# Attention: the transposes of the row maxima stand one score unit later

**Profiler page.** How to read it: one execution, slowest core, us unless ns; L and a number is a source line. 1 busy time by engine, 2 the same in 40 slices (tenths; PEclk the granted TensorE clock), 3 DMA queues, 4 the chain that set the end, 5 groups by cost and what they waited for, 6 DMA issues and landing times. The chain is left out here.

```text
span 1043.1 us, 22638 instructions
## 1 busy us (share of the span) xinstructions
PE 862.9 (83%) x8503; PEld 611.2 (59%) x8503; DVE 605.0 (58%) x2052; ACT 459.4 (44%) x1082; POOL 288.2 (28%) x538
## 2 busy tenths in 40 slices
PE   6874914899968999998999889969889999987884
PEld 3542913777746666657886345534466666576462
DVE  1874695465547878746343634450278878475264
ACT  2573511000003666663232876463246766655054
POOL 0770311355532333330001300000023333340635
PEclk9996556655557999999788999878879999998788
DMA  5055453513210263002000000000000000092461
GB/s 124 1 116 115 123 176 119 108 38 81 55 37 2 50 177 63 2 2 91 1 1 23 6 0 1 1 0 1 1 1 2 2 3 2 2 237 84 173 255 49
DMA packets 54437, 60.48 MB, mean 58 GB/s; under 512 B 9050, under 2 KB 40248, under 8 KB 54073
## 3 DMA queue, kind: packets, MB, share of 16 engines
q1 hardware_dynamic: 43976, 44.31, 15.8%
q10 hardware_dynamic: 7488, 6.85, 2.5%
q0 software_dynamic: 2864, 7.89, 2.2%
HBM read 29.75 MB, written 25.99 MB: 53 GB/s over the span
## 5 line engine op out<-in xcount | busy, mean ns | idle before, releaser
L837 DVE CUSTOM_DVE_ANT_0 l_masked_scores<-psum,mask_q_rows 128x128 bf16<-128x128 f32 (+3 forms) x512 | 220.0, 488 | 60.2 <-PE psum L776 60.2
L854 ACT ACTIVATE l_probs<-psum 128x512 f32<-128x512 f32 (+1 forms) x384 | 171.7, 530 | 75.9 <-PE psum L762 75.8
L868 POOL TENSOR_SCALAR_AFFINE_SELECT l_probs<-l_probs 128x256 f32<-128x256 f32 x256 | 101.5, 409 | 358.1 <-ACT l_probs L854 352.8
L776 PE MATMUL psum<-kb_heads,q_heads 32*128 32x384 f32 (+3 forms) x512 | 93.5, 488 | 10.4 <-DVE l_neg_max_rows L828 8.7
L776 PE MATMUL psum<-l_k_heads,l_q_heads 32*128 32x384 f32 (+3 forms) x512 | 93.8, 492 | 4.4 <-DVE l_neg_max_rows L828 2.7
L762 PE MATMUL psum<-l_q_and_max,l_k_heads 32*128 32x384 f32 (+3 forms) x512 | 91.6, 462 | 0.0
L762 PE MATMUL psum<-l_q_and_max,kb_heads 32*128 32x384 f32 (+3 forms) x512 | 90.9, 457 | 0.0
L796 PE MATMUL psum<-l_probs,rows_32k 128*32 128x256 f32 (+1 forms) x1536 | 82.5, 347 | 1.1 <-POOL l_probs L868 1.1
L776 PEld LDWEIGHTS psum<-kb_heads,q_heads 32*128 32x128 f32 x512 | 58.9, 197 | 18.0 <-DVE l_neg_max_rows L828 8.9
L641 POOL TENSOR_TENSOR v_new_and_ones<-v_and_k_rows 32x128 f32<-32x128 f32 x128 | 54.9, 446 | 49.1 <-DVE v_and_k_rows L618 45.5
L776 PEld LDWEIGHTS psum<-l_k_heads,l_q_heads 32*128 32x128 f32 x512 | 59.5, 198 | 12.0 <-DVE l_neg_max_rows L837 3.9
(11 more groups left out here) (351 smaller groups left out, 1684.7 us busy)
## 6 DMA issues: line engine op xcount, KB each, us to landing
sorted_scratch<-l1p_zeros SPq DMA_DIRECT2D x23, 257.0 KB, 7.1
gram_scratch<-rows_32k SPq DMA_DIRECT2D x4, 1024.0 KB, 5.2
rows_32k<-v_new_and_ones SPq DMA_DIRECT2D x64, 64.0 KB, 2.6
x_rows<-in_L_attn_x_dram SPq DMA_DIRECT2D x16, 128.0 KB, 6.7
heads_scratch<-rows_32k SPq DMA_DIRECT2D x2, 1024.0 KB, 5.4
heads_scratch<-q_kb_T SPq DMA_DIRECT2D x2, 1024.0 KB, 6.0
inverse_scratch<-block_inv SPq DMA_DIRECT2D x2, 1024.0 KB, 4.0
q_heads<-heads_scratch SPq DMA_DIRECT2D x2, 1024.0 KB, 7.0
```

Source lines behind the costliest of these rows:

```text
L776: mm = nc.tensor.matmul(ps[:, row_bank(G, u, i), o:o + w], QT(b, gq)[r, t * P:(t + 1) * P], KT(b, gq)[r, 0:w], start=True, stop=True)
L837: last = nc.vector.tensor_tensor_reduce(out=junk[:, n % 4, o:o + w], in0=ps[:, row_bank(G, u, i), o:o + w], in1=g.maskq[:, N - w:N], scale ...
L854: nc.scalar.activation(PT[:, G % 2, 2 * (u % 2) + i, o:o + w], ps[:, e_bank(G, u, i), 0:w], ACT.Exp, scale=SCALE).then_inc(x_ok, 1)
L868: last = nc.gpsimd.affine_select(out=d, in_=d, pattern=[[0, 2], [1, P]], compare_op=ALU.is_ge, fill=0.0, base=0, channel_multiplier=-1)
```

**Old kernel.**

| what | value |
|---|---|
| time, median of 3 | 1048.63 us (1046.24 to 1048.93) |
| the profiled execution's own time | 1044.79 us |
| its span | 1043.1 us |
| PE busy | 862.9 us (83%) |
| DVE busy | 605.0 us (58%) |
| ACT busy | 459.4 us (44%) |
| first to last maxima addition (line 843), layer 0 | 318.1 to 457.6 us |
| the same, layer 1 | 759.4 to 899.4 us |
| from 800 to 820 us | PE 18.58 of 20 us, DVE 16.24, ACT 13.25, clock 1.00 |

**Computes.**

```python
# layer 0 (q, k rotated, v from a chunked triangular solve, 4 x 512 rows)
scores = jnp.einsum('bqhd,bkhd->bhqk', q, k) * scale
scores = jnp.where(mask, scores, -jnp.inf)
attn = jax.nn.softmax(scores, axis=-1)
out = jnp.einsum('bhqk,bkhd->bqhd', attn, v).reshape(b, n, d)
# layer 1 (one key head and one value head for all 16 query heads)
scores = jnp.einsum('bqhd,bkd->bhqk', q, k) * scale
scores = jnp.where(causal, scores, jnp.finfo(scores.dtype).min)
attn = jax.nn.softmax(scores, axis=-1)
ctx = jnp.einsum('bhqk,bkd->bqhd', attn, v).reshape(B, S, D)
```

**Modification.**

`maxT(G + 1)` is issued behind the unit with index 4, no longer behind the one with index 3. The second value product stays behind index 3, where nothing now stands between it and the scores. In the order of row banks the maxima now follow the row unit issued with index 4. The two order lists are identities and alter nothing.

```diff
--- before.py
+++ after.py
@@ -672,27 +672,30 @@
 UNITS = 6
 PTW = 1280
 PT_AT = [0, 512, 1024, 896]
+SCORE_ORDER = [0, 1, 2, 3, 4, 5]
+ROW_SEQ = [0, 1, 2, 3, 4, 5]
 PV_TURNS = [(1, 0, 256), (3, 256, 512)]
 LEAD = 9
-MAXT_AT = 3
-PV_NEEDS = [max(u for u in range(UNITS) for kb, _ in KEYS[u // 2] if kb * P < q1) + 1 for _, q0, q1 in PV_TURNS]
+MAXT_AT = 4
+SCORE_POS = {u: i for i, u in enumerate(SCORE_ORDER)}
+PV_NEEDS = [max(SCORE_POS[u] for u in range(UNITS) for kb, _ in KEYS[u // 2] if kb * P < q1) + 1 for _, q0, q1 in PV_TURNS]
 
 
 def row_unit(n):
 
-    return [(n // UNITS, n % UNITS)] if n < UNITS * NGRP else []
-
-
-SCORE_AT, ROW_AT, UNIT_AT = {}, {}, {}
+    return [(n // UNITS, ROW_SEQ[n % UNITS])] if n < UNITS * NGRP else []
+
+
+SCORE_AT, ROW_AT = {}, {}
 for _n in range(LEAD):
     for _i in range(2):
-        ROW_AT[_n // UNITS, _n % UNITS, _i] = len(ROW_AT)
+        ROW_AT[_n // UNITS, ROW_SEQ[_n % UNITS], _i] = len(ROW_AT)
     if _n == UNITS - 1:
         ROW_AT[0, UNITS, 0] = len(ROW_AT)
 for _G in range(NGRP):
     for _k in range(UNITS):
         for _i in range(2):
-            SCORE_AT[_G, _k, _i] = len(SCORE_AT)
+            SCORE_AT[_G, SCORE_ORDER[_k], _i] = len(SCORE_AT)
             for _H, _u in row_unit(LEAD + UNITS * _G + _k):
                 ROW_AT[_H, _u, _i] = len(ROW_AT)
         if _k == MAXT_AT and _G + 1 < NGRP:
@@ -753,7 +756,7 @@
                 if part == 0:
                     if SCORE_AT[G, u, i] >= 4:
                         pe.wait_ge(x_ok, SCORE_AT[G, u, i] - 3)
-                    if u == 0 and i == 0:
+                    if u == SCORE_ORDER[0] and i == 0:
                         pe.wait_ge(row_ok, ROW_AT[G, UNITS, 0] + 1)
                 kb, o = KEYS[u // 2][part]
                 o -= SPAN[u // 2][0]
@@ -768,7 +771,7 @@
                 if part == 0:
                     if ROW_AT[G, u, i] >= 4:
                         pe.wait_ge(row_ok, ROW_AT[G, u, i] - 3)
-                    if streamed and u == 0 and i == 0 and gq == 0:
+                    if streamed and u == ROW_SEQ[0] and i == 0 and gq == 0:
                         pe.wait_ge(g.heads_ld[b], 16 * (5 if b else 6))
                 t, o = ROWS[u][part]
                 w = (t + 1) * P
@@ -778,7 +781,7 @@
                     mm.then_inc(row_ps, 1)
 
             def maxT(G):
-                pe.wait_ge(row_ok, max(ROW_AT[G, UNITS, 0] - 3, ROW_AT[G, UNITS - 1, 1] + 1))
+                pe.wait_ge(row_ok, max(ROW_AT[G, UNITS, 0] - 3, ROW_AT[G, ROW_SEQ[-1], 1] + 1))
                 for t in range(4):
                     last = nc.tensor.transpose(ps[:, row_bank(G, UNITS, 0), t * P:(t + 1) * P], mx[:, G % 2, t, :], g.idf[:, :])
                 last.then_inc(row_ps, 1)
@@ -814,7 +817,7 @@
                     maxT(0)
             for G in range(NGRP):
                 for k in range(UNITS):
-                    step([(G, k)], row_unit(LEAD + UNITS * G + k))
+                    step([(G, SCORE_ORDER[k])], row_unit(LEAD + UNITS * G + k))
                     if k == MAXT_AT and G + 1 < NGRP:
                         maxT(G + 1)
                     for x, turn in enumerate(PV_TURNS):
@@ -847,8 +850,8 @@
             for n, (G, u, i) in enumerate(SCORE_AT):
                 b, gq = G // HG, G % HG
                 if u < UNITS:
-                    act.wait_ge(e_ps, 2 * UNITS * G + 2 * u + i + 1)
-                    if u == 0 and i == 0 and G >= 2:
+                    act.wait_ge(e_ps, 2 * UNITS * G + 2 * SCORE_POS[u] + i + 1)
+                    if u == SCORE_ORDER[0] and i == 0 and G >= 2:
                         act.wait_ge(pv_ok, len(PV_TURNS) * (G - 1))
                     o, w = SPAN[u // 2]
                     nc.scalar.activation(PT[:, G % 2, 2 * (u % 2) + i, o:o + w], ps[:, e_bank(G, u, i), 0:w], ACT.Exp, scale=SCALE).then_inc(x_ok, 1)
@@ -860,7 +863,7 @@
         @block.gpsimd
         def _(pool):
             for G in range(NGRP):
-                for u in range(UNITS):
+                for u in SCORE_ORDER:
                     for part, (kb, o) in enumerate(KEYS[u // 2]):
                         if part == 0:
                             pool.wait_ge(x_ok, SCORE_AT[G, u, 1] + 1)
```

**Predicted.** TensorE was taken to bound the kernel in the attentions. Of 0.71 us a group removed, the wait for the addition left 4.12 - 4.05 = 0.07 us, about 2 us in thirty groups: 1047 us expected, range 1040 to 1055 us.

**Outcome.** Run time went down by 1.0%.

The kernel with the change takes 1035.30 us (median of 14 runs, 1026.66 to 1043.02), the kernel before 1044.65 us in the same series (median of 14, 1040.03 to 1050.13). The ratio is 0.9898 with a 95% interval of 0.9869 to 0.9926: about 1% faster.

The account below looks back on a forecast made before the run.

Parts of the forecast that it names:

- The wait moves from the transposes to the scores: TensorE's 0.71 us wait for VectorE's maxima becomes a wait for the addition at line 762; 0.07 us a group stay won.
- The chain: Transposes to next group's first scores: value product, scores of index 4, rows read, addition 0.68 us, signal 0.05 us.
- the start of the value product: At index 3, put about 0.2 us after that index's scores end; the product then takes 1.65 us.
- the sum: End of index 3's scores to next group's first scores: 1.85 + 0.78 + 0.69 + 0.68 + 0.05 = 4.05 us, against 4.12 before.
- everything from the next group's start on: After the next group's first scores the forecast reckoned no change; its reckoning ended there, with 0.07 us a group.
- The strongest way to the other side: Addition 0.25 us later in each group, time about 1056 us; chance of slower by over 0.3%: 0.28.

**Why the prediction was wrong.**

The forecast was no measurable change (1047 us, 0.07 us won per group); the kernel became 1% faster, 1035.30 against 1044.65 us. Of the 11.7 us between forecast and measurement, 4 us are the starting point: the kernel before took 1048.63 us in the three runs that the forecast went by, and 1044.65 us in fourteen. The rest, about 8 us, is 0.28 us a group (0.35 us won, not 0.07) in thirty groups.

**The main cause.** TensorE used to wait 0.77 us a group at the transposes for VectorE (0.71 us in the list of waits, where the ends of matmuls are modelled; 0.77 us is what the stretch lost when nothing but the wait was taken out of it). That wait went, and 0.54 us of it came back in front of the next group; 0.23 us are left. Besides, the scores of the next group's first two units ran 0.42 us faster, of which 0.30 us were lost again two units later; 0.12 us are left. Together -0.77 + 0.54 - 0.42 + 0.30 = -0.35 us a group, 9.27 to 8.92 us in the trace, about 10 us in thirty groups.

**"The wait moves from the transposes to the scores": right.** The trace after has next to no wait for VectorE at the transposes (one of 0.3 us in twelve groups) and a wait of 0.34 us at the first transposed score of each group, for the addition. The chain is real: with the transposes one unit later still, right ahead of the next group, that wait is 1.07 us, the group takes 9.60 us and the kernel 1055.04 us, against 1043.18 us for the kernel before.

**First step that failed: the start of the value product, 0.26 us too late in the sum.** The value product was put 0.2 us behind the end of the fourth unit's scores. There is no such pause: in the kernel after it starts at 379.28, a little before the end that the trace models for the last of these scores (378.76 + 0.59 = 379.35). And with the transposes alone moved behind the value product, the stretch from the third unit to that product takes 1.95 us, 0.77 us less than before, where the sum had 0.71 - 0.2 = 0.51 us. Against that, from the fifth unit to the next group it takes 2.30 us and not 2.20: the addition ends at 374.16 and the scores start at 374.31, 0.15 us for the signal where 0.05 had been put. Up to the next group's start the change is thus worth 0.07 + 0.26 - 0.10 = 0.23 us.

**Second step that failed: everything from the next group's start on was taken to last as long as before.** It went unsaid; the sum ended at that start. The remaining 0.12 us lie behind it, a gain of 0.42 and a loss of 0.30 us. The stretch of the first two units had stops in it that no line of waits shows in full: before, the four starts of its first unit are spread over 0.44 us (376.90 to 377.34), the last of them behind a read that VectorE ended at 377.28; after, they lie within 0.02 us. Each row result needs a bank that VectorE has read, each transposed one a bank that ScalarE has read. The fifth, sixth and next first unit came back to back before; now the transposes and the wait for the addition lie between them, and the banks are free in time. The stretch fell from 2.35 to 1.93 us. That it is the banks is shown by leaving work out in the kernel before. With the reads of the fifth and sixth unit halved the spread falls to 0.28 us and the stretch to 2.19 us; with the exponentials halved as well, the first start comes 0.11 us earlier on top, and fifth unit to value product takes 3.25 instead of 3.52 us. From the last of the four starts to the value product it is 1.91 or 1.92 us in every one of these kernels, before and after included, so the spread is the whole of the 0.42 us. With the transposes moved behind the value product, where nothing separates those units, the 2.35 us stayed.

**Part is given back.** TensorE now arrives at the fourth unit while VectorE is still reading the rows of the second: 2.25 instead of 1.95 us. With the reads of the first two units shortened this falls to 1.97 us and the group to 8.64 us.

**The strongest way to the other side**, an addition 0.25 us later in each group, did not occur: the chain behind the value product was 0.10 us longer than reckoned, not 0.25, and the value product itself came 0.26 us earlier.

**What the change left on the table.** The wait at the transposes need not be exchanged for another: put behind the value product of the same unit, 1.65 us of work hide VectorE's backlog and the addition is still early. The group takes 8.49 us, the kernel 1025.01 us against 1041.95 us, ratio 0.9827 (0.9796 to 0.9857).

Open: why the signal from the addition to the first scores took 0.15 us and not 0.05 has not been looked into.

**What to carry to other kernels.**

When a wait is moved, follow the order of work once around the whole loop, not only to the next start: a unit that comes later may find its buffers free and run faster, and one behind it may then overtake the engine that feeds it. Read the starts of the same instructions in two neighbouring rounds; a stop spread over short pieces shows there and not in the list of waits. Where a producer waits for a backlog, put independent work of at least that length ahead of the wait before moving the wait itself closer to its consumer.

**What the runs showed of the hardware.**

Matmuls on different 32-row parts of TensorE start within 0.02 us of each other and run side by side: row scores of one pair of heads and transposed scores of the other pair, 374.31 to 374.33 us in the kernel after. With ten row units ahead both kinds use the same pair's parts, and the second kind starts 0.75 us behind the first (380.81, 381.56); the stretch of indices 2 and 3 then takes 2.77 us instead of 1.95. The Trainium skill, TensorEngine Tiling (Array Packing), "Key Properties", states that different tiles can execute weight loads and matmuls in parallel; the traces agree.

Between 32-row scores, value products and full-array transposes TensorE changes the way its array is divided. In the kernel after the last value product matmul starts at 380.73 and the first scores behind it at 380.93, the last transpose at 373.04 and the scores behind it at 373.24: 0.20 us each time, where two starts of the same kind lie 0.11 us apart (matmuls of 128 columns). The same page and section says that changing the tiling mode drains TensorE; the trace agrees in so far as about 0.1 us more passes at such a change.
